# Ten convolution groups among the layer norms and attention, six in the first five feed-forward steps, the first tile's projection and split in steps 5 and 6

### Which function is being tuned?

```python
xc = lax.conv_general_dilated(xc, conv_w, (1, 1), 'SAME', ..., feature_group_count=D_INNER)
xa = jax.nn.silu(xc + conv_b[None, :, None, None])
x_dbl = jnp.einsum('bkdl,kcd->bkcl', xs, x_proj_w)
...
delta = jax.nn.softplus(dts + dt_proj_b[None, :, :, None])
out_y = _selective_scan(xs, delta, A, Bs, Cs, Dk)
...
t = t + _L1_attn_ref(_ln_t(t), ...)   # (q k^T) v without a softmax
t = t + _L1_ffn_ref(_ln_t(t), ...)    # two quantised linear layers with a relu between
```

### What does the change do?

The order of instructions changes on every engine; no instruction does other work, and no buffer changes. Groups 3 and 4 go on PE between the Gram matrix and the small attention matmuls, groups 5 and 6 ahead of the first transposes of the quantised tokens, 7 and 8 ahead of the second, and 9 behind them. Feed-forward step 0 has groups 10 and 11, steps 1 to 4 one each, steps 5 to 7 none. Projection and the first split stand in step 5, the rest of the split in step 6. The store of the first tile's B and C and its first loads are issued at the end of the image before.

```diff
+CONV_STEPS = [range(10, 12), range(12, 13), range(13, 14), range(14, 15), range(15, 16)]
+TAKE_STEPS = [range(8, 10), range(10, 12), range(12, 13), range(13, 14), range(14, 16)]
...
 (sync)
                 if more:
                     sp.dma_start(ahead, x_t[b + 1]).then_inc(x_loaded, 16)
+                    store_bc(b + 1, start)
                 sp.wait_ge(out_ready, b * PER["out_ready"] + 8)
+                if more:
+                    sp.sem_inc(passed, 1)
+                    loads_of(b + 1, range(-2, 2))
                 sp.dma_start(o_t[b], yout.rearrange("p j c -> p (j c)")).then_inc(out_stored, 16)
+                if more:
+                    loads_of(b + 1, range(2, 6))
...
 (tensor)
                 m.then_inc(gram, 1)
+                if more:
+                    conv(b + 1, range(3, 4))
                 for g in range(G):
+                    if more and g == 4:
+                        conv(b + 1, range(4, 5))
...
                     if g % 4 == 0:
                         if more:
-                            conv(b + 1, range(3 + g // 2, 5 + g // 2))
+                            conv(b + 1, range(5 + g // 2, 7 + g // 2))
...
                 pe.wait_ge(ft_copied, b * PER["ft_copied"] + G)
+                if more:
+                    conv(b + 1, range(9, 10))
...
-                    if more:
-                        conv(b + 1, range(7 + 9 * c // 8, 7 + 9 * (c + 1) // 8))
+                    if more and c < 5:
+                        conv(b + 1, CONV_STEPS[c])
...
                     m.then_inc(f2_ready, 1)
-                if more:
-                    project(b + 1, start, range(4))
+                    if more and c == 5:
+                        project(b + 1, start, range(4))
+                if more:
                     project_dt(b + 1, start, 0)
                     project_dt(b + 1, start, 1)
...
 (scalar)
                 if more:
                     take_conv(b + 1, range(0, 1))
+                    copy_in(b + 1, range(3, 4))
                 for g in range(G):
+                    if more and g == 4:
+                        take_conv(b + 1, range(1, 2))
+                        copy_in(b + 1, range(4, 5))
...
-                    take_conv(b + 1, range(2, 3))
+                    take_conv(b + 1, range(2, 4))
                 act.preload_act_table_set("natural_log_exp_and_others")
                 normed(2)
                 if more:
-                    copy_in(b + 1, range(3, 5))
+                    copy_in(b + 1, range(5, 7))
                 normed(3)
                 if more:
-                    copy_in(b + 1, range(5, 6))
-                    take_conv(b + 1, range(3, 4))
-                    copy_in(b + 1, range(6, 7))
+                    take_conv(b + 1, range(4, 5))
                 for g in range(G):
-                    if g == 4:
-                        if more:
-                            take_conv(b + 1, range(4, 5))
+                    if more and g == 4:
+                        copy_in(b + 1, range(7, 8))
+                        take_conv(b + 1, range(5, 6))
+                        copy_in(b + 1, range(8, 9))
+                        take_conv(b + 1, range(6, 7))
...
-                    take_conv(b + 1, range(5, 6))
+                    copy_in(b + 1, range(9, 10))
+                    take_conv(b + 1, range(7, 8))
...
+                    if more and c < 5:
+                        copy_in(b + 1, CONV_STEPS[c])
+                        take_conv(b + 1, TAKE_STEPS[c])
                     act.wait_ge(f2_ready, b * PER["f2_ready"] + c + 1)
...
                     act.copy(o16[:, c % 2, :], ps[:, 3, 0:4 * C]).then_inc(f_rounded, 1)
-                if more:
-                    take_projection(b + 1, start)
-                    middle(b + 1, start)
-
-                    act.preload_act_table_set("natural_log_exp_and_others")
+                    if more and c == 5:
+                        take_projection(b + 1, start)
+                        act.preload_act_table_set("natural_log_exp_and_others")
+                    if more and c == 6:
+                        middle(b + 1, start)
+                if more:
                     softplus(b + 1, start, 0)
                     softplus(b + 1, start, 1)
...
 (vector)
                 dve.tensor_copy(gs, ps[0:C + 1, 0, 0:C + 1]).then_inc(small_copied, 1)
+                if more:
+                    conv_taps(b + 1, range(2, 3))
...
                 dve.tensor_copy(m3s, ps[0:C + 1, 0, 0:C]).then_inc(small_copied, 1)
                 if more:
-                    conv_taps(b + 1, range(2, 3))
+                    conv_taps(b + 1, range(3, 5))
                 add_attention(range(0, 4))
...
-                layer_norm(3, lambda: conv_taps(b + 1, range(3, 4)) if more else None)
+                layer_norm(3, lambda: conv_taps(b + 1, range(5, 7)) if more else None)
...
-                    conv_taps(b + 1, range(4, 7))
+                    conv_taps(b + 1, range(7, 10))
...
-                    if more:
-                        conv_taps(b + 1, range(7 + 9 * c // 8, 7 + 9 * (c + 1) // 8))
+                    if more and c < 5:
+                        conv_taps(b + 1, CONV_STEPS[c])
...
-                if more:
-                    rests(b + 1, start)
-                    low(b + 1, start)
+                    if more and c == 5:
+                        rests(b + 1, start)
+                    if more and c == 6:
+                        low(b + 1, start)
+                if more:
                     finish_delta(b + 1, start, 0)
                     finish_delta(b + 1, start, 1)
```

More of the change, by code:

```diff
@@ L460, in load_c, with loads_of @@
                 spread(cp[:, u % CR, :], tile, NS, u, c_loaded[u % CR])
-            def image(b, more):
-                store_bc(b, start)
-                for g in range(-2, UNITS):
+            def loads_of(b, steps):
+                for g in steps:
                     t, u = unit(g + 2)
@@ L473, in image @@
                             store_bc(b, tiles[t.s + 1])
+            def image(b, more):
+                loads_of(b, range(6, UNITS))
                 sp.wait_ge(y_summed, b * PER["y_summed"] + UNITS)
@@ L477, in image @@
                     sp.dma_start(ahead, x_t[b + 1]).then_inc(x_loaded, 16)
+                    store_bc(b + 1, start)
                 sp.wait_ge(out_ready, b * PER["out_ready"] + 8)
+                if more:
+                    sp.sem_inc(passed, 1)
+                    loads_of(b + 1, range(-2, 2))
                 sp.dma_start(o_t[b], yout.rearrange("p j c -> p (j c)")).then_inc(out_stored, 16)
+                if more:
+                    loads_of(b + 1, range(2, 6))
                 sp.wait_ge(out_stored, b * PER["out_stored"] + 16)
                 sp.sem_inc(states_free, 1)
+            store_bc(0, start)
+            loads_of(0, range(-2, 6))
             with sp.Fori(0, NB - 1) as b:
@@ L1020, in image @@
                     take_conv(b + 1, range(0, 1))
+                    copy_in(b + 1, range(3, 4))
                 for g in range(G):
-                    if g == 4:
-                        if more:
-                            take_conv(b + 1, range(1, 2))
+                    if more and g == 4:
+                        take_conv(b + 1, range(1, 2))
+                        copy_in(b + 1, range(4, 5))
                     act.wait_ge(tt_ready, b * PER["tt_ready"] + g + 1)
```

### What did one profiled run look like?

How to read it: one execution, slowest core, us unless ns; L and a number is a source line. 1 busy time by engine, 2 the same in 40 slices (tenths; PEclk the granted TensorE clock), 3 DMA queues, 4 the chain that set the end, 5 groups by cost and what they waited for, 6 DMA issues and landing times.

```text
span 12201.0 us, 107683 instructions
## 1 busy us (share of the span) xinstructions
PE 10533.6 (86%) x27344; PEld 3838.4 (31%) x27344; DVE 11088.3 (91%) x7502; ACT 5651.3 (46%) x7131; POOL 9685.6 (79%) x4292
## 2 busy tenths in 40 slices
PE   6888888888888888888888888888888888888887
PEld 2222333223333233233333333323333223332223
DVE  7999889998899978999789997899978999799997
ACT  3444444444444444444444444444444444444443
POOL 4999659996599955999569995699946999479994
PEclk8999989999899998999989999899988999889998
DMA  3666436664366643666446663466634666356663
GB/s 108 202 202 204 144 108 202 202 202 137 114 203 202 201 130 120 203 204 201 123 129 202 201 205 113 136 204 204 200 106 143 202 204 204 98 154 202 202 202 89
DMA packets 587323, 2078.70 MB, mean 170 GB/s; under 512 B 86877, under 2 KB 87549, under 8 KB 583479
## 3 DMA queue, kind: packets, MB, share of 16 engines
q1 hardware_dynamic: 586646, 2071.18, 56.8%
HBM read 2041.48 MB, written 29.36 MB: 170 GB/s over the span
## 4 chain that ended last, share of the span: by engine, by line
issue 24%; PE 22%; POOL 20%; DVE 20%; ACT 7%; DMA 5%; SPq 1%; DVEq 0%; ACTq 0%; POOLq 0%
POOL work L1427 14%; DVE work L1231 13%; DMA work<-bc 5%; POOL work L1437 4%; PE ps L624 3%; PE ps L626 3%; DVE ps L1213 3%; PE ps L532 2%; PE ps L566 2%; PE ps L611 2%; POOL both L1411 2%; ACT work L918 2%; PE ps L635 1%; ACT ps L913 1%; DVE ps L1164 1%
## 5 line engine op out<-in xcount | busy, mean ns | idle before, releaser
L1427 POOL TENSOR_TENSOR work<-work 128x1024 f32<-128x1024 f32 x3072 | 7167.6, 2357 | 498.5 <-DVE work L1231 441.2
L1231 DVE TENSOR_TENSOR_SCAN work<-work,carry,ps 128x1024 f32<-128x1024 f32 x1728 | 3956.2, 2331 | 0.0
L624 PE MATMUL ps<-work,ident 128*128 128x512 f32 x8192 | 3797.8, 599 | 0.0
L918 ACT ACTIVATE work<-both,a_neg 128x1024 f32<-128x1024 f32 x2304 | 2580.1, 1142 | 1143.6 <-DVE work L1231 1112.5
L1213 DVE TENSOR_TENSOR ps<-both,ps 128x1024 f32<-128x1024 f32 x2304 | 2722.4, 1216 | 141.9 <-PE ps L611 131.3
L611 PE MATMUL ps<-stack,sel_b 96*128 96x512 bf16 x4608 | 1473.9, 404 | 1245.8 <-DVE work L1231 1211.3
L913 ACT ACTIVATE ps<-both,a_neg 128x1024 f32<-128x1024 f32 x768 | 858.2, 1117 | 3474.2 <-DVE work L1231 3474.2
L626 PE MATMUL ps<-work,fold 128*64 128x512 f32 x4096 | 2149.9, 669 | 0.0
L624 PEld LDWEIGHTS ps<-work,ident 128*128 128x128 f32 x8192 | 1576.2, 192 | 1543.2 <-issue 1314.8
L1437 POOL TENSOR_TENSOR work<-both,work 128x1024 f32<-128x1024 f32 x768 | 1805.5, 2351 | 14.7 <-issue 8.1
L1231 DVE TENSOR_TENSOR_SCAN work<-ps,carry,work 128x1024 f32<-128x1024 f32 x576 | 1341.5, 2329 | 94.6 <-POOL work L1437 49.2
(11 more groups left out here) (163 smaller groups left out, 7694.2 us busy)
## 6 DMA issues: line engine op xcount, KB each, us to landing
work<-bc SPq DMA_DIRECT2D x2560, 512.0 KB, 4.1
work<-bc SPq DMA_DIRECT2D x2560, 256.0 KB, 6.1
bc<-proj SPq DMA_DIRECT2D x128, 128.0 KB, 4.0
both<-in_x SPq DMA_DIRECT2D x8, 1536.0 KB, 9.4
work<-in_x SPq DMA_DIRECT2D x8, 1536.0 KB, 6.3
out<-y SPq DMA_DIRECT2D x8, 1536.0 KB, 5.1
y<-in_conv_w SPq DMA_DIRECT2D x1, 864.0 KB
sel_b<-in_sel_b SPq DMA_DIRECT2D x1, 576.0 KB
```

The lines of the kernel that those rows point to most:

```text
L624: m = pe.matmul(bank(YB + q), ident[:, :], p, start=(u == 0), stop=(u == U0 - 1))
L918: act.activation(da[:, v_index(u) % DR, :], src, ACT.Exp, scale=scale).then_inc(da_ready, 1)
L1231: dve.tensor_tensor_scan(scan_order(h[:, u % HR, :], tile.k), scan_order(decay, tile.k), scan_order(new, tile.k), 0.0 if tile.first else c ...
L1427: pool.tensor_tensor(c_, h[:, u % HR, :], c_, ALU.mult).then_inc(p_done, 1)
```

### How fast was the old version?

| what | value |
|---|---|
| time, median of 3 runs (lowest to highest) | 12207.72 us (12204.77 to 12213.22) |
| the profiled execution, its time and its span | 12202.82 us, 12201.0 us |
| busy share of the span: PE, DVE, ACT, POOL | 86%, 91%, 46%, 79% |
| mean granted TensorE clock | 0.927 |

### Did it help?

New time over old: 1.0026, so close to no change.

| | before | after |
|---|---|---|
| time, median of 20 runs (lowest to highest) | 12207.0 us (12198.68 to 12216.91) | 12238.08 us (12229.33 to 12251.42) |
| the profiled execution, its time and its span | 12202.82 us, 12201.0 us | 12236.61 us, 12234.8 us |
| mean granted TensorE clock | 0.927 | 0.931 |

The ratio is 1.0026, 95% interval 1.0019 to 1.0032: slower by 31 us, with an interval of 23 to 39 us. One run among the experiments, of the kernel with the late part alone, took 16100.12 us at a mean granted clock of 0.596, where its other eleven took 12192 to 12210 us; the ratios and intervals leave it out. The busy times hardly move, as the first lines of the page of after show; what moved is waiting.

The account below looks back on a forecast made before the run. Only seven changes of image: a chain through PE, DVE and ACT sets the time there; PE is full in feed-forward steps. 22 - 15 + 3 = 10 us later, taken as 8, times seven 56 us: 12262 us, range 12190 to 12310.

Parts of the forecast that it names:

- the third norm start about 10 us later: Attention, each change of image: groups 3 and 4 precede the small matmuls, so the layer norm starts about 10 us later.
- PE stand 7 us at group 7: Group 7 needs group 4's bank, taken by ACT behind the second norm; PE stands about 7 us, restarts at half clock.
- the first relu 22 us later: Start of feed-forward, each change of image: first relu about 22 us late, with three groups more done.
- the stretch from there to the last group 15 us shorter: Feed-forward step 0 to the end of group 15: about 15 us shorter.
- 3 us more behind the last group: Behind group 15: its SiLU and the middle split about 2 us later each, less overlap; PE projects after idling; plus 3 us.
- 8 of its 10 us per change: Sum per change of image: 10 us later, taken as 8 because clock losses may be smaller.
- strongest way to the other side: Full PE clock through attention, group 7 and step 5's projection gives back about 13 us: 12180 us; faster by over 0.2%: 0.13.

### Why was the prediction right, and which of its terms missed?

The forecast was slower, 12262 us within 12190 to 12310; 12238.08 us were measured, against 12207.0 before. The main cause of the loss: three more convolution groups ahead of the feed-forward steps, and with them waits of PE for ACT and half-clock stretches. With the late part of the change alone (nine groups in five steps, the projection and split laid over steps 5 and 6), and layer norms and attention left as they were, the kernel took 12200.34 us beside 12196.84 us, ratio 1.0002, interval 0.9993 to 1.0011: no cost and no gain that shows. Against that kernel the three groups put the first relu off by 20.7 us, of which 14.2 us are their own time on PE at the full clock (4.74 us each), and the stretch behind is only 13.1 us shorter. The largest single piece that was tested is the late SiLU of group 4. With only this SiLU moved ahead of the third norm the kernel was 10 us above before instead of 31.

Point by point, means over the seven changes of image:

- The forecast had the third norm start about 10 us later, as PE does groups 3 and 4 first. It was 8.4 us.
- It had PE stand 7 us at group 7, whose PSUM bank group 4 still holds, and restart at half clock. In the first change of image the trace has 7.56 us, and corner taps of 5.79 us where they take 3.6 us at the full clock. That the wait matters was tested: taking group 4 early gave 21 us of the 31 (between 7 and 35, by the scatter of both times). It did not vanish, though: 4.42 us of it moved on to group 8, whose start hangs on ACT's copy of group 7's input; this stands in ACT's order behind the copies of the transposed tokens, and they behind the fourth norm.
- It had the first relu 22 us later; 20.3 were measured.
- It had the stretch from there to the last group 15 us shorter; 15.9 were measured (54.5 to 38.7).
- It had 3 us more behind the last group; 1.0 was measured (29.7 to 30.6). This term missed by most; the first two were 1.7 and 0.9 us off. The forecast let PE project behind an idle time as before, which is at half clock, 8.1 us. In the changed kernel the clock rose part way, and the projection took 5.4 to 5.7 us: 2.5 us less. No run shows this to be a property of the overlap: in the kernel with the late part alone, and with group 3's taps moved forward on DVE, the same projection in the same place took 8.0 us in 13 of 14 changes of image. With the late part alone the end behind the last group was 3.1 us longer than before, the forecast's own figure.
- The forecast took 8 of its 10 us per change, to allow for the clock, and with the projection at half clock throughout it would have been near that (5.4 + 2.5 = 7.9 us, an estimate). The measured sum is 20.3 - 15.9 + 1.0 = 5.4 us. Times seven it is 38 us; the scans between the changes took 1.2 us less each, which the forecast did not have, and 31 us were left. Without the allowance for the clock the forecast would have lain further off.
- Two slips of arithmetic are in the forecast: 12207.7 plus seven times 8 is 12264, not 12262; and 13 us given back against a loss of 10 leave a gain of 3 us a change, not 4, so 12187 us instead of 12180. Either lies outside its own range.

The forecast's strongest way to the other side was a full clock through attention, group 7 and the projection. Little of it came: the attention matmuls took 13.6 us (6.46 and 7.14, at 0.56 and 0.50 granted) where they had taken 13.97, group 7 restarted at half clock, and the projection was at the full clock for its last five matmuls of eight.

What the late part does was forecast as "15 us shorter, then 3 us more", without a word on which half of the change carries the loss. The runs add it: the overlap of projection and split with steps 5 to 7 is worth 43 us against the same kernel without it (12284.49 us, 74 us above before), but it only pays for having left those steps without convolution. There PE no longer sets the pace: in the first change of image it stands 4.25 us for ACT ahead of step 5's last matmuls and 6.14 us for POOL ahead of step 7's.

What stays open: of the 5.4 us a change, 2.7 are left with group 4 taken early. Group 8's wait for its input copy (4.42 us), group 9's for the token copies (about 1.5 us) and group 11's for its bank (about 1.3 us), with the half-clock restart at group 8, stand in the trace of that kernel; none of these was taken away by itself. Moving group 3's taps into DVE's idle time, alone or together with group 4's early SiLU, brought nothing (12254.08 and 12230.25 us, 44 and 20 us above before). Nor was the earlier issue of the first tile's loads tried alone; with it and the late part together the time did not change.

The Trainium skill, "PSUM — Partial Sum Buffer", Engine vs sequencer instructions, says that ScalarE's queue is strictly first in, first out; the trace agrees, with a SiLU whose data DVE had finished at 1570.60 us (its ten tap instructions begin at 1563.16 and take 7.44 us) and which ran at 1600.05 us, behind the fourth norm's instructions in ACT's order.

### What carries over to other kernels?

When work is woven by hand into in-order engines, check for each piece moved forward not only that the unit which does it is free, but where in the other engines' orders its buffers are handed back: here a bank whose data was complete 29 us earlier was released only behind a norm. Emptying the last steps to overlap another chain with them is worth only what those steps did not already hide (43 us against the same kernel without the overlap, nothing against the kernel before); compare against the kernel before, not against the same kernel without the overlap. And an idle gap filled on one engine (DVE's 6.15 us) is a gain only if the next wait of the chain is not on another engine: the third norm started 1.7 us earlier, where 3.7 us of work had been moved.

### What did the runs show of the hardware?

In this kernel the granted clock weighs as much as a small reordering. The timeline gives idle gaps of much the same length ahead of the projection, and the windows over the projection give its mean clock. After, behind 4.25 us of idle PE, with 1.00 granted over the gap:

```profile
1658.50:1662.80 4.30, 0.04 (x2) 0.03 (x2) 3.04 (x6) 1.20 (x3) 0.41 (x1) 1.00 0.00 0
1663.50:1669.20 5.70, 5.70 (x12) 1.65 (x10) 3.25 (x6) 1.00 (x3) 2.11 (x3) 0.74 0.00 0
```

With group 3's taps moved forward, also in the first change of image and behind 4.26 us of idle PE, the clock had fallen within the gap (0.70 over it) and stayed at 0.50, the lower of its two levels, 1.2 GHz, for all 8.1 us of the projection:

```profile
1655.90:1660.20 4.30, 0.08 (x1) 0.00 (x0) 3.04 (x6) 1.17 (x3) 0.45 (x1) 0.70 0.00 0
```

The gap and the 17 us of work ahead of it are alike to 0.01 us a row, and still 2.4 us differ. The clock over the gap does not tell it either: in two other changes of that kernel, and in all seven with the late part alone, it was 1.00 over the gap, and the projection took 8.0 us at 0.50. Over seven changes such differences make up to 17 us, as much as the moves that were tested. With group 4's SiLU and group 3's taps both moved the projection was at half clock in six changes of seven, with group 4's SiLU alone in two; this is 1.4 us a change, more than the 0.9 us by which the next image started later. What makes the clock fall in one and not in the other stays open. The fall does not come with length alone: 1.26 us of waiting ahead of group 11 were followed by corner taps of 5.40 us in the changed kernel, and 1.27 us by 3.70 us with group 4 taken early.

A table load of ScalarE costs 1.28 us here, with the SiLU starting 0.01 us behind it (1598.76 + 1.28 against 1600.05). The Trainium skill, "ScalarE: Activation LUTs", What ACT_TABLE_LOAD costs, gives about 1283 ns for it, which agrees, and about 1380 ns of drain besides, for every switch of set; here the measurement decides, and the rows show no such drain, neither behind the load nor ahead of it, where it starts 0.03 us after the Exp (1598.52 + 0.21 against 1598.76).
